# A fused two-layer block on one core: where the second half's attention steps stand among the expert tiles, a shorter load queue, and a third bank for an expert's sum

## The edit

1. **Load queue.** SP no longer waits for `b1_evac` and `b1_stored` ahead of loads. It issues the last parts of x, then the first half of `l1w` (weights of the second attention), then experts 0 and 1 and the rest. The store of `b1rows` and the load of the first four experts' bias rows are issued by ACT; SP loads the other two parts of the rows later, in front of expert 2.
2. **Normalisation of the second half.** Statistics of tiles 4 to 7 are taken by DVE ahead of the loop (`norm_stats(4, 8)`), and POOL, not DVE, normalises them there; PE transposes them ahead of the loop. The norm statistics and two `normalise` leave the loop.
3. **The keys' copies.** All three copies of the second attention's keys are DVE's, where ACT had two.
4. **Order in the loop.** The second half's attention stands at tiles 1 to 24, where it stood at 8 to 28; the products of the second attention's values and their transposes, the second router and its gates stand some tiles earlier as well. Small pieces use banks 3 and 6 in turn, where all used bank 3.
5. **The third bank.** `YB` gives expert 2's sum bank 3, so `gated(0)` need not free bank 4 until expert 3. `gated(0)` stands at tile 11, before at 9.
6. **Weights' waits.** The first tile of an expert waits for the high part alone, and its third matmul for the low part. Bias and W1's high part stay at tile 4e-3, W2's high part goes to 4e-2, behind that tile's Relu.

```diff
@@ SyncE @@
-            load_expert(0)
             eng.dma_start(xs[:, 4:5, :], xv[:, 0, 2:3, :]).then_inc(s["x_loaded2"], 16)
             eng.dma_start(xs[:, 5:8, :], xv[:, 1, 0:3, :]).then_inc(s["x_loaded2"], 16)
+            eng.dma_start(l1w[:, 0:2 * INNER], l1w_in[:, 0:2 * INNER]).then_inc(s["l1wa_loaded"], 16)
...
-            eng.wait_ge(s["b1_evac"], 1)
-            eng.dma_start(b1_dram, b1rows[:]).then_inc(s["b1_stored"], 16)
-            eng.dma_start(l1w[:, 0:2 * INNER], l1w_in[:, 0:2 * INNER]).then_inc(s["l1wa_loaded"], 16)
-            eng.wait_ge(s["b1_stored"], 16)
-            for e0, n, row in B1:
...
+            load_expert(0)
             load_expert(1)
...
+            eng.wait_ge(s["b1_stored"], 16)
+            for e0, n, row in B1[1:]:
...
             load_expert(2)
@@ GpSimd @@
+            inv_root(3, 4, 8)
+            eng.wait_ge(s["rstd_ready"], 3)
+            for t in range(HTILE, NTILE):
+                last = eng.tensor_scalar(xn[:, t, :], xs[:, t, :], mv[:, t, 0:1], rstd[:, t:t + 1], ALU.subtract, ALU.mult)
+            last.then_inc(s["xnb_ready"], 1)
             fold_rows(0)
...
+            low1(0)
             inv_rms(0)
             inv_rms(1)
-            low1(0)
...
             for e in range(2, E):
                 fold_rows(e)
-                if e == 2:
-                    inv_root(6, 6, 8)
-                if e == 6:
-                    inv_rms(3)
-                if e == 7:
-                    inv_root(8, 6, 8)
-                low1(e)
+                if e == 3:
+                    inv_rms(2)
+                low1(e)
+                if e == 3:
+                    inv_rms(3)
                 low2(e)
-                if e == 5:
-                    inv_rms(2)
-                if e == 6:
-                    inv_root(7, 4, 6)
+                if e == 3:
+                    inv_root(6, 4, 6)
+                if e == 4:
+                    inv_root(7, 6, 8)
@@ ScalarE, ahead of the loop @@
+            eng.wait_ge(s["b1_evac"], 1)
+            eng.dma_start(b1_dram, b1rows[:]).then_inc(s["b1_stored"], 16)
...
+            e0, rows, row = B1[0]
+            eng.wait_ge(s["b1_stored"], 16)
+            eng.dma_start(row[:, 0:rows * F], b1_dram[0:FT * rows, :].rearrange("(a f) p -> a (f p)", a=1)).then_inc(
+                s["b1_loaded"], 16)
             exps(1)
             wt_evac(0)
-            prep_evac(0)
             high1(0)
+            squares(0)
             wt_evac(1)
-            squares(0)
...
             for u in range(N_A, N_VT):
                 prep_evac(u)
+            xt_evac(3, 2, HT, HT)
@@ ScalarE, in the loop @@
-                if n == 11:
-                    exps(2)
-                if n == 14:
-                    exps(3)
+                if n == 3:
+                    exps(2)
+                if n == 4:
+                    exps(3)
+                if n in (11, 12):
+                    squares(n - 9)
+                if n in (15, 17, 18):
+                    prep_evac(N_VT + {15: 0, 17: 1, 18: 2}[n])
@@ TensorE @@
             scores(1)
+            prep_keys(0)
             weights_transposed(0)
-            prep_keys(0)
...
             def prep_pair(u):
-                eng.wait_ge(s["pevac_d"], 1)
+                eng.wait_ge(s["pevac_d"], N_A)
...
             def input_transposes(c):
+                if c >= 2:
+                    eng.wait_ge(s["pevac_a"], on_act(N_VOT - 1))
...
             def up(n):
-                    eng.wait_ge(s["w1_split"], e + 1)
+                    eng.wait_ge(s["whi_ready"], 2 * e + 1)
...
                 mm(dst, wh, xlo[:, t], False, False)
+                if half == 0 and ft == 0:
+                    eng.wait_ge(s["w1_split"], e + 1)
                 mm(dst, wl, xhi[:, t], False, True).then_inc(s["up_done"], 1)
...
-                if n == 14:
-                    weights_transposed(2)
-                if n == 16:
-                    attend(2)
-                if n == 17:
-                    weights_transposed(3)
-                if n == 19:
-                    attend(3)
-                if n == 24:
+                if n in (7, 9):
+                    weights_transposed(2 + (n - 7) // 2)
+                if n in (10, 11):
+                    attend(n - 8)
+                if n in (14, 16, 17):
+                    prep_values(N_VT + {14: 0, 16: 1, 17: 2}[n])
+                if n == 18:
                     input_transposes(2)
-                if n == 27:
+                if n == 20:
                     input_transposes(3)
+                if n in (22, 24, 26):
+                    prep_pair(N_VOT + n - 22)
+                if n == 25:
                     logits(1)
+                if 28 <= n <= 33:
+                    vo(n - 28)
@@ VectorE @@
+            eng.wait_ge(s["x_loaded2"], 32)
+            norm_stats(4, 8)
             row_max(0)
...
-                if n == 14:
+                if n == 5:
                     weights(2)
...
-                if n == 17:
+                if n == 7:
                     weights(3)
-                if n == 9:
+                if n == 11:
                     gated(0)
-                if n == 21:
+                if n == 12:
                     residual1(2)
-                if n == 22:
+                if n == 14:
                     residual1(3)
```

365 lines of the change are left out of this document (170 added, 195 removed).

## What the kernel has to compute

```
x = x + tanh(g_xattn[0]) * diff_attention(layernorm(x), ctx)     # scores[0] - lam*scores[1], rms norm, @ Wo.T
x = x + tanh(g_ffn[0])   * moe(layernorm(x))                     # below
x = x + tanh(g_xattn[1]) * masked_attention(layernorm(x), ctx)   # 16 heads, + bo
x = x + tanh(g_ffn[1])   * quantised_glu(layernorm(x))           # max over all of x, round, silu(gate)*up, round

def moe(x):                                                      # E = 8 experts, F = 512
    gate = top_p(softmax(x @ Wr + br), 0.8)
    h = relu(x @ W1[e] + b1[e]);  y = h @ W2[e] + b2[e]          # all experts
    return sum over e of gate[e] * y[e]
```

## The kernel as it stood

| | |
|---|---|
| median of three runs | 209.27 us |
| the profiled execution's own time, and its span | 208.37 us, 206.6 us |
| PE busy | 158.4 us (77%) |
| DVE busy | 137.1 us (66%) |
| ACT busy | 103.1 us (50%) |
| POOL busy | 60.4 us (29%) |
| TensorE's mean granted clock | 0.88 |
| one Relu `hhi` (x64), one `hlo` (x64), mean | 595 ns, 687 ns |

### Profiler output for the unedited kernel

The page is one execution under the profiler, slowest core; times in us unless marked ns, Lnnn a source line. Parts: engine busy times, 40 slices in busy tenths (PEclk is TensorE's granted clock), DMA queues, the critical chain, the costliest instruction groups (busy, mean ns, idle before and its releaser), DMA issues.

```text
span 206.6 us, 2451 instructions
## 1 busy us (share of the span) xinstructions
PE 158.4 (77%) x756; PEld 124.6 (60%) x756; DVE 137.1 (66%) x320; ACT 103.1 (50%) x283; POOL 60.4 (29%) x74
## 2 busy tenths in 40 slices
PE   0929559995970949938999999999999999067131
PEld 0819448873850737827777787777888889041031
DVE  2560852699668365693748758489999446957884
ACT  2462653682755243715455588666996250036140
POOL 2221661727517036471800001053222202300010
PEclk9985995899997596995999999999999999958855
DMA  6789007153651404202000023101212000000003
GB/s 164 192 246 315 17 7 251 24 138 101 210 203 29 174 0 172 83 0 51 0 3 0 3 62 94 54 0 51 51 54 52 0 0 0 2 3 0 0 0 102
DMA packets 7891, 15.02 MB, mean 73 GB/s; under 512 B 1043, under 2 KB 3251, under 8 KB 7621
## 3 DMA queue, kind: packets, MB, share of 16 engines
q1 hardware_dynamic: 7478, 14.67, 22.7%
q10 hardware_dynamic: 400, 0.20, 0.3%
HBM read 14.29 MB, written 0.57 MB: 72 GB/s over the span
## 4 chain that ended last, share of the span: by engine, by line
PE 58%; DVE 26%; ACT 8%; DMA 4%; issue 3%; SPq 0%; DVEq 0%; ACTq 0%
PE ps L707 52%; PE ps L704 6%; DVE hlo L1257 5%; ACT hhi L618 3%; DMA l1w<-in_l1w 2%; DVE xn L1086 2%; DVE hmx L1384 2%; DMA early_sb<-in_early 2%; DVE l1w L1390 2%; DVE stats L1076 1%; ACT A L456 1%; DVE PR L1123 1%; ACT w2hi L496 1%; DVE kvo L1419 1%; DVE SC L1122 1%
## 5 line engine op out<-in xcount | busy, mean ns | idle before, releaser
L1257 DVE SCALAR_TENSOR_TENSOR hlo<-ps,hhi 128x512 fp32r<-128x512 f32 x64 | 43.9, 687 | 42.4 <-ACT hhi L618 41.7
L618 ACT ACTIVATE hhi<-ps 128x512 fp32r<-128x512 f32 x64 | 38.0, 595 | 38.3 <-PE ps L707 37.7
L707 PE MATMUL ps<-xhi,w1hi 128*128 128x512 f32 x64 | 32.3, 505 | 2.9 <-POOL w1lo L367 1.5
L707 PE MATMUL ps<-xhi,w1lo 128*128 128x512 f32 x64 | 27.1, 423 | 0.0
L707 PE MATMUL ps<-xlo,w1hi 128*128 128x512 f32 x64 | 27.0, 422 | 0.0
L707 PE MATMUL ps<-hlo,w2hi 128*128 128x512 f32 x64 | 26.5, 413 | 0.0
L707 PE MATMUL ps<-hhi,w2hi 128*128 128x512 f32 x64 | 26.3, 411 | 0.0
L707 PE MATMUL ps<-hhi,w2lo 128*128 128x512 f32 x64 | 26.3, 410 | 0.0
L351 POOL TENSOR_TENSOR rstd<-ve,mhalf 128x2 f32<-128x2 f32 (+1 forms) x12 | 8.8, 733 | 41.0 <-DVE ve L1081 40.8
L367 POOL TENSOR_TENSOR w1lo<-raw,w1hi 128x512 fp32r<-128x512 f32 x8 | 10.2, 1275 | 29.1 <-ACT w1hi L493 29.1
L707 PEld LDWEIGHTS ps<-xhi,w1hi 128*128 128x128 f32 x64 | 13.2, 207 | 6.6 <-issue 2.7
(11 more groups left out here) (181 smaller groups left out, 299.5 us busy)
## 6 DMA issues: line engine op xcount, KB each, us to landing
raw<-in_experts SPq DMA_DIRECT2D x8, 512.0 KB, 5.3
G<-gates_dram SPq DMA_DIRECT2D x16, 256.0 KB, 3.3
w1r<-in_experts SPq DMA_DIRECT2D x8, 256.0 KB, 4.1
l1w<-in_l1w SPq DMA_DIRECT2D x2, 1024.0 KB, 6.7
l1w<-in_ffnw SPq DMA_DIRECT2D x1, 560.0 KB, 6.8
early_sb<-in_early SPq DMA_DIRECT2D x1, 333.0 KB, 3.4
xs<-in_x SPq DMA_DIRECT2D x2, 128.0 KB, 2.7
out<-xs SPq DMA_DIRECT2D x2, 128.0 KB, 1.9
```

The costliest lines, as they stand in the source:

```text
L618: eng.activation(hhi[:, n % 4, :], ps[:, UPB[n % 3], :], ACT.Relu).then_inc(s["hi_ready"], 1)
L707: return eng.matmul(dst, lhsT, rhs, start=start, stop=stop)
L1257: eng.scalar_tensor_tensor(hlo[:, n % 4, :], ps[:, UPB[n % 3], :], 0.0, hhi[:, n % 4, :].bitcast(F32), ALU.max, ALU.subtract).then_inc(s[" ...
```

## A guess before measuring

Before: second 32 tiles bound by PE's work, first 32 losing 27.4 of 78.10 us to waits and low clock. Span 29.1 + 65.1 + 59.0 + 35.4 = 188.6, plus 1.8 and 0.9: forecast 191 us (187 to 195; range 182 to 200).

## On the chip

The kernel now needs 5.5% less time.

The changed kernel takes 197.25 us (median), the kernel before, timed beside it, 208.56: a ratio of 0.945 with an interval of 0.931 to 0.959. The change is worth 11.3 us; 18 were forecast. (Medians are taken over all executions of a kernel; ratios leave out those that took over 1.5% longer than its fastest.) The profiled execution took 197.77 us with a span of 196.0, where the sum of the prediction said 188.6.

The account below looks back on a forecast made before the run.

Parts of the forecast that it names:

- The three waits and their replacement: First 32 tiles: three long PE waits, 12.5 us, shrink to 2.1; new waits at tiles 12, 16, 17 to 18 total 5.8.
- Head: Ahead of the loop: the first `up` starts at about 29.1 us instead of 30.66, 1.5 us earlier.
- The `l1w` step: Ahead of the loop: the load PE waited 2.2 us for, until 15.49, is issued some 6.5 us earlier, there near 11.
- Work of the first 32 tiles: First 32 tiles at full clock without waits: 42.7 us of tiles, 8.0 between them, 3.4 moved in; 54.1 us.
- smaller waits: First 32 tiles before the change: 5.6 of the 27.4 us lost, the rest beside long waits and low clock.
- Clock: First 32 tiles: low clock costs 3.1 us at the loop's start, as before, and nothing after it.
- The slower rival: First 32 tiles: waits of 1 to 2 us hold PE at the low clock throughout; 234 us, chance 0.03.
- Second stretch, tail: Other 32 tiles: 62.4 less 3.4 of moved work, 59.0 us, no idle time; tail untouched at 35.4.
- DVE against POOL: First 32 tiles: DVE steps stretched beside POOL instructions, DVE about 60 us, stretch 70 for 65; 196 us, chance 0.11.
- No new waits: First 32 tiles: POOL and ACT keep ahead, nothing of the 7.9 us of waits remains; 183 us, chance 0.24.
- the waits only move: First 32 tiles: the three long waits and their low clock return at tiles 7, 9 and 18; 202 us, chance 0.08.
- nothing is gained: First 32 tiles: bound by expert loads, the stretch keeps its 78 us; 205 to 209 us, chance 0.04.

Follow-up runs that it names:

- e3: Changed kernel with POOL's `inv_rms(2)` and `inv_rms(3)` behind expert 3's low parts and `inv_root(6)` behind expert 4's fold; 192.32 us, ratio 0.920.
- e2: Changed kernel with 22 unread 128x128 matmuls on PE ahead of the products `A`, in the wait for the third key copy; 200.84 us, ratio 0.961.
- e12: Changed kernel with one edit: SP, not ACT, waits for the bias store and loads the first bias row; 199.64 us, ratio 0.964.
- e5: Changed kernel with the load queue of before: SP issues expert 0 first and stores and loads the bias rows, ACT issues nothing; 199.14 us, ratio 0.955.
- e10: e9 with expert 2's high parts one tile later on ACT; 183.62 us, ratio 0.878.
- e9: e7 with 14 unread 128x128 matmuls on PE in the gaps between the products `A` and the first `up`; 187.21 us, ratio 0.891.
- e7: Changed kernel with the head of e6 and POOL's order of e3 together; 184.93 us, ratio 0.888.
- e1: Changed kernel with DVE's third key copy moved ahead of the first residual; 196.1 us, ratio 0.936.
- e6: Changed kernel, head rebuilt: SP loads the first bias row; expert 0's high parts, POOL's `inv_rms` and DVE's copy, statistics and `tbo` reordered; 190.13 us, ratio 0.912.
- e4: Changed kernel with the third bank undone: expert sums alternate between banks 4 and 5, `gated(0)` at tile 10; 196.44 us, ratio 0.940.

## Looking back

### Why the prediction was right and where it was wrong

**The three waits and their replacement: right.** Tiles 12, 16 and 17 to 18 were put at 1.8, 2.0 and 2.0 us and cost 1.49, 1.87 and 1.08; tiles 6 and 7 were put at 2.1 together and cost 0.61 and 0.81. The sum is 5.9 instead of 7.9, each at the place and for the engine that was named, and e3 showed the cause at tiles 12 and 16 (POOL in `inv_rms`) by taking it away.

**Head: wrong, and the largest miss, 4.8 us.** The step that failed is "Folding 1.3, bias 0.6, `high1` 0.6, on which ACT stands, and the squares of chunk 0 behind it at 17.0". It has no term for the bias row's trip, and none for POOL's four normalisations. Measured: the normalisations took 3.36 us and held the fold until 15.55, it was done at 16.81, the row was back a little later still, at 17.04, and the squares started at 18.27. That is 1.3 us at the squares and 1.5 at the products `A` (22.87 instead of 21.4). Of the other 3.3 of the 4.8, 3.0 are the clock: in the wait of 2.55 us it fell, and from the products to the first `up` it took 11.06 us, where e2 took 8.06 at full clock and I had 7.7. I had moved a store from SP to ACT and priced it as an issue, not by when it lands (5.9 us later, before 1.8) and what stands behind the row that comes back by it. ACT's own wait for the store is not the price: e12 takes it away and wins nothing. The `l1w` step came as described: PE waits for it no more. That e5 is 1.6 us later with the old queue, near my 1.5, is chance, since there PE stands for x's last tiles and not for `l1w`.

**Work of the first 32 tiles: 2.8 us short.** Without waits and at full clock I had 54.1 us; e10 runs them at clock 1.00 in 61.66 us, of which PE is busy 56.9:

```profile
26.08:87.74 61.66, 56.88 (x294) 44.97 (x294) 49.99 (x101) 42.19 (x102) 34.17 (x36) 1.00 0.36 121
```

0.8 of it is work that moved on top of my 3.4 (the second stretch fell by 4.2), the other 2.0 the side pieces at "some two dozen small matmuls". The rows of before had it already: PE is idle for 15.04 us there, 12.5 of them in the three long waits, so the "smaller waits" that I put at 5.6 are 2.5, and the other 3.1 were work that my count had left out. The sum then dropped the 5.6 without a reason, and this part of it came back.

**Clock: 5.5 us in the loop, not 3.1.** 8.44 us at its start and 3.42 behind the waits at tile 16, at 0.46 each. "I leave 3.1 us for the loop's start, as before, and nothing after it" failed: the level fell at 69.67, behind waits of 1.49 and 1.25 us and in a third of 0.62, where I had gone by waits of 2.7 us and longer. And what the low clock at the start costs is not 0.46 of its length: where the loop began at full clock (e2, e9), PE waited that much longer for the gates. The slower rival (half clock over the whole stretch) stayed far off.

**Second stretch, tail: right** (58.23 for 59.0, 35.39 for 35.4), and without an idle us in the second stretch.

**The rivals.** "DVE against POOL" names a mechanism that exists, but not what made the time: the measured 197 lies in the 195 to 199 that I gave to it, and that is chance. DVE's work in the first 32 tiles was 48.5 us, not some 60, and the time came from the head. Where the mechanism does cost, it is at a narrower place than I priced: three small router steps on the way to PE cost 2.3 us and more when they meet POOL (e9, e10). The Trainium skill, "SBUF — State Buffer", "Who interferes with whom", has it that a VectorE instruction with two SBUF inputs and a GpSimd instruction that reads SBUF keep each other out for a whole instruction; the trace agrees, 0.19 us without POOL and 1.17 to 1.19 beside it. In the changed kernel, whose loop starts at half clock, these steps missed POOL by luck: the last one starts at 48.06, POOL's low part at 48.08. In e5 and e12, which start the loop at half clock too, the last step meets it (1.27 us), and PE waits 1.72 and 1.73 for the gates. So the 0.61 us at tile 6 is right in part by luck. "No new waits" fell by the 5.86 us; that the waits only move or that nothing is gained fell with the 11.3.

**Of what was to be seen:** PE idle 5.9 us (6 to 9 said, so just under), longest waits at tiles 12 and 16 for POOL and ACT's part of the same chain, none over 3: seen. Clock at 0.5 in the loop only at its start: not seen (69.67 to 73.09). The first `up` near 29: not seen; "a first `up` after 31" was named as the sign of a wrong forecast and is the one that came. The time itself is outside the 187 to 195 of the forecast and inside the range of 182 to 200.

**A better version.** e10 has 183.62 us, 0.878 of the kernel before and 13.6 us under the change, though it runs 14 matmuls that nobody reads; e7 without them has 184.93, and the two are not told apart (0.874 to 0.883 and 0.880 to 0.896).

### What to carry to other kernels

When an engine takes over the issue of a transfer, price the time to its landing with the traffic of that moment and everything that stands behind it in that engine's order, and then look for the next queue at which the same late datum stops someone else: here taking one of the waits away (e12) or one copy out of the queue (e1) brought 1 us or nothing, and taking all of them away 7. When a stretch at the low clock is priced, ask what PE would wait for if it came earlier. And before small steps on the way to PE are placed on DVE, see which POOL instructions stand beside them: here a step of 0.19 us that came just behind the start of a POOL instruction of 1.26 lasted to its end, 1.17 to 1.19 us.

### What the runs showed of the hardware

- A store of 16 KB, issued by ACT behind 2.5 MB of loads that SP had issued (1 MB of `l1w`, two experts of 768 KB), had landed 5.9 us after its issue (6.2 in e1, 6.3 in e6, 6.9 in e12, 7.1 in e4, 7.7 in e7); issued by SP before the change, with only expert 0 of these loads ahead of it, 1.8, and 3.1 in e5. The Trainium skill, "DMA: Bandwidth & Descriptors", "Issuing engines are not separate DMA queues", says that transfers of all issuing engines run on the same 16 engines and interleave, so that another issuer only saves sequencer time; the trace agrees as far as it goes: the new issuer bought no faster landing. How much of the 5.9 is the traffic ahead and how much the issuer, no run here tells apart.
- POOL normalises a tile of 128x128 with two scalars per partition in 0.84 us (3.36 for four); DVE does two in 0.60 where POOL is idle (at 4.75 us), and in 0.93 each, on average, beside it.
- One head can start the loop at either level: e4, whose head is the changed kernel's, starts it at clock 1.0 (23.5 to 33.8 us, first `up` at 32.18), waits 4.34 us for the gates at tile 6 and has tile 7 16.5 us behind tile 0; the changed kernel starts it at 0.5 (first `up` at 33.93), waits 0.61 and has 14.7. Their times are the same, 196.4 and 197.3.
